# Expert weights that travel with the rows, rows turned two tiles ahead, nine square roots moved to VectorE, and one GELU a tile

## Chip, cores and metric

The kernel runs on one core of a Trainium2 chip. The metric is the device time of an execution in microseconds (us); a kernel's time is the median of its runs.

## The reference

Input x is 4 sequences of 1024 rows of 128 floats (4096 rows). One block with two normed halves is computed, all in float32:

```
x = layernorm(x + silu(ema(x) + x * omega))     # ema: causal convolution along the sequence, per column,
                                                # a sum of two exponentials
logits = x @ router_w.T + router_b              # 8 experts; top 2, softmax over the two
out    = sum over the two experts e of  cw_e * (gelu(x @ w1[e].T + b1[e]) @ w2[e].T + b2[e])
x = layernorm(layernorm(out + x) * ln_w + ln_b) # w1[e]: 512 x 128, w2[e]: 128 x 512, exact gelu
```

A layernorm here has no weights of its own; the inner one of the last line has ln_w and ln_b.

## The kernel before

**First half, by chunks.** There are 16 chunks of 256 rows (`NCH`), numbered a. Columns of x lie on partitions. For a chunk VectorE makes two scans (`scans`), the two exponentials; for the first seven chunks (`HEAD` = 7) TensorE (PE) sums the parts (`sum_v`), for the others ScalarE and VectorE do (`scale_h1`, `mix_v`). Then tanh on ScalarE (`tanh_v`), the product `s` on VectorE (`mix_s`), and `turn_s` on PE, which brings the rows onto partitions, centres them and gives the router's logits. `squares` (ScalarE) sums the squares, the root of the norm is `rs_a`, one power of -0.5 on GpSimd (POOL, L419), and `norm` (VectorE) scales the rows (`x2`, which is `xw[0]`) and the logits. ScalarE copies the rows for the second expert (`second`, into `xw[1]`).

**Routing.** Batches of 2 or 4 blocks of 128 rows (11 batches, 32 blocks) go through `choose` (top two, VectorE), `count` (PE) and `place` (VectorE), which give each row its slot in a table in HBM, sorted by expert. GpSimd scatters each block twice with an indirect DMA (`scatter`, 64 in all, L400): a row has 129 floats, 128 of data and its own number. Expert lists are extended at six points (`append`, phases), so that tiles of 128 slots can start before all rows are routed; `append_rest` closes the lists, and `clear_tail` on the SP queue fills the end of each expert's last tile.

**Second half, by tiles.** 71 tiles of 128 slots (`NSLOT`), numbered n. SP loads the tile's expert's w1 with its bias (`load_w`, 516 floats a partition, from HBM, 5 buffers) and its rows (`load_x`), both three tiles ahead. On PE: `turn_x` (transpose), `up` (4 products), `down` (4 products and a bias product with w2, which stays in SBUF). On ScalarE: `move_x`, `gelu` (four operations of 128 columns, each with its own bias column), `move_y`. GpSimd scatters the tile's 128 results back by row number (`answer`, 71 in all, L409). PE's order for tile n is up(n), turn_x(n+1), down(n-1); ScalarE's is move_x(n+1), gelu(n), move_y(n-1).

**Closes.** For each 256 rows `close(j)` gathers both answers (`load_y`, SP), multiplies each with its weight and adds them to x2 (L921, L926: four operations of VectorE of 128 columns), then both last norms. Their two roots are one power on GpSimd (`rs_d`, L429), which covers one norm of this close and one of the close before. The products are followed by `nmr` and `u` (which wait for the root), `zl`, the statistics, and `ve_d`, for which the next root waits. The weights `wts` come from one tanh over all blocks (`rth`, at tile 36 on ScalarE) and two operations of VectorE. Gathers 0 to 9 need tiles up to 48 answered, the last one all 71.

**Order.** All queues are in order and written out by hand: tables give the tile at which a step of chunk a is taken (`S_AT` for turn_s, `Q_AT` squares, `H_AT`, `T_AT`, `X_AT` second, `C_AT` count, `Y_AT` gathers, `Z_AT`, `R_AT`, `O_AT`, `T0_AT` tails), and `POOL` gives GpSimd's sequence: `A_AT[a]` is the number of scatters ahead of the root of chunk a, `EARLY[k]` lists the answers that stand ahead of scatter k, and `P_AT[j]` is the answer behind which the root of close j comes. The head (up to tile 0) ends on PE with 8 turns of w2 (`turn_w2`, moved by ScalarE in `move_w2`, L507) and 14 warm-up products (`warm`, L602).

## Time and profile before

| | |
|---|---|
| median of 3 runs | 254.57 us (253.44 to 255.09) |
| the profiled execution | 254.04 us, of which the span of the trace is 252.3 |
| mean granted TensorE clock | 0.917 of full |
| busy share of the span | PE 76%, VectorE 57%, ScalarE 63%, GpSimd 67% |
| DMA | 44.44 MB, hardware queue 50.9% of 16 engines, GpSimd's queue 10.0% |

Busy shares are means over stages with different limits. In the rows further down, "idle before" is the time in which an engine did nothing ahead of an instruction, with what ended it; "issue" means that nothing which the profile shows was waited for. In names of rows, POOL is GpSimd, DVE VectorE, ACT ScalarE. A float32 product of PE appears as two records.

### The profile page before, as it was taken

How to read it: one execution, taken by the hardware profiler on the slowest of the kernel's cores; microseconds unless marked ns; L12 is line 12 of the kernel's file. 1: busy time of each engine (PE TensorE's matmuls, PEld its weight loads, DVE VectorE, ACT ScalarE, POOL GpSimd, SP SyncE). 2: the span in 40 equal slices, each digit the busy share in tenths (PEclk: the TensorE clock that was granted, in tenths of full speed). 3: DMA queues.
4: the chain of work that ended last, by engine and by line, in shares of the span. 5: the costliest groups of instructions: out<-in, count | busy, mean ns of one | idle time of the engine just before them, and what ended most of it. 6: DMA issues, size and time to landing. Idle time of an engine off the chain costs nothing.

```text
span 252.3 us, 6294 instructions
## 1 busy us (share of the span) xinstructions
PE 192.8 (76%) x1549; PEld 181.3 (72%) x1549; DVE 143.3 (57%) x652; ACT 158.8 (63%) x642; POOL 169.4 (67%) x192
## 2 busy tenths in 40 slices
PE   2997927979999759989389999999969988940000
PEld 1886917869999749989379989999959877830000
DVE  5689999559666766420593000000077898889820
ACT  3254352299987666577347666777759998964420
POOL 7137857857788878777877777777747767874220
PEclk9999985799999997999979999999999999995555
DMA  4905754446776474766168878777589899633110
GB/s 114 376 34 129 209 160 116 119 126 177 185 216 182 122 212 116 182 176 178 52 193 226 225 219 257 221 219 230 168 271 293 258 281 308 200 117 95 42 42 0
DMA packets 37373, 44.44 MB, mean 176 GB/s; under 512 B 5603, under 2 KB 25323, under 8 KB 37083
## 3 DMA queue, kind: packets, MB, share of 16 engines
q1 hardware_dynamic: 33019, 35.16, 50.9%
q0 software_dynamic: 4320, 8.89, 10.0%
q8 instruction: 14, 0.23, 0.4%
q14 instruction: 20, 0.16, 0.2%
HBM read 31.99 MB, written 12.04 MB: 175 GB/s over the span
## 4 chain that ended last, share of the span: by engine, by line
PE 25%; DMA 16%; DVE 16%; issue 14%; POOL 10%; ACT 8%; SPq 6%; POOLq 1%; ACTq 0%; DVEq 0%
PE bank_z L624 10%; PE bank_y L633 9%; DMA answers<-y_sb,xs 7%; POOL answers L409 6%; DMA xs<-slots_in 5%; DMA x_sb<-in_xT 4%; ACT gt L485 3%; POOL rs_d L429 2%; PE bank_z L602 2%; DVE h L720 2%; POOL slots_in L400 2%; PE bank_x L616 2%; SPq L259 1%; PE bank_s L582 1%; SPq L317 1%
## 5 line engine op out<-in xcount | busy, mean ns | idle before, releaser
L624 PE MATMUL bank_z<-xT_sb,w_now 128*128 128x128 f32 x568 | 80.6, 286 | 7.1 <-ACT xT_sb L478 6.9
L409 POOL DMA_INDIRECT answers<-y_sb,xs x71 | 70.2, 989 | 20.3 <-issue 13.8
L485 ACT ACTIVATE gt<-bank_z,w_now 128x128 f32<-128x128 f32 x284 | 81.3, 382 | 0.1
L633 PE MATMUL bank_y<-w,gt 128*128 x568 | 78.8, 283 | 2.1 <-ACT gt L485 2.1
L400 POOL DMA_INDIRECT slots_in<-xw,slots x64 | 64.1, 1002 | 21.0 <-issue 16.9
L624 PEld LDWEIGHTS bank_z<-xT_sb,w_now 128*128 128x128 f32 x568 | 70.3, 195 | 10.5 <-ACT xT_sb L478 9.6
L633 PEld LDWEIGHTS bank_y<-w,gt 128*128 128x128 f32 x568 | 70.6, 195 | 5.3 <-issue 3.5
L478 ACT ACTIVATE xT_sb<-bank_x 128x128 f32<-128x128 f32 x71 | 19.9, 280 | 37.1 <-PE bank_x L616 36.9
L921 DVE SCALAR_TENSOR_TENSOR z<-yg,wts,xw 128x128 f32<-128x128 f32 x32 | 10.0, 349 | 39.2 <-DMA yg<-answers 37.7
L429 POOL TENSOR_TENSOR rs_d<-ve_d,power 128x4 f32<-128x4 f32 x17 | 18.5, 1089 | 19.2 <-DVE ve_d L959 14.4
L493 ACT ACTIVATE y_sb<-bank_y 128x128 f32<-128x128 f32 x71 | 21.9, 308 | 1.8 <-PE bank_y L635 1.8
L616 PE MATMUL bank_x<-ident,xs 128*128 128x128 f32 x71 | 20.0, 281 | 3.6 <-DMA xs<-slots_in 3.6
L471 ACT ACTIVATE o_sb<-u,nmr,rs_d 128x128 f32<-128x128 f32 x32 | 14.4, 512 | 11.0 <-DVE nmr L931 11.0
L419 POOL TENSOR_TENSOR rs_a<-ss,power 128x2 f32<-128x2 f32 x16 | 11.6, 724 | 12.3 <-ACT sq L457 12.0
L582 PE MATMUL bank_s<-cr,s 128*128 128x136 f32 x64 | 12.4, 300 | 7.2 <-DVE s L736 5.4
L720 DVE TENSOR_TENSOR_SCAN h<-q,h,x_sb 128x256 f32<-128x256 f32 x24 | 16.7, 737 | 0.4 <-PE bank_y L570 0.3
L635 PE MATMUL bank_y<-b_rows,ones 128*128 x71 | 15.7, 221 | 0.0
L582 PEld LDWEIGHTS bank_s<-cr,s 128*128 128x128 f32 x64 | 9.5, 198 | 7.7 <-DVE s L736 5.8
L748 DVE SCALAR_TENSOR_TENSOR logit<-bank_s,rs_a,row_sb 128x8 f32<-128x8 f32 x32 | 5.7, 218 | 14.4 <-POOL rs_a L419 14.4
L457 ACT ACTIVATE sq<-bank_s 128x129 f32<-128x129 f32 x32 | 8.7, 286 | 8.0 <-PE bank_s L582 7.7
L616 PEld LDWEIGHTS bank_x<-ident,xs 128*128 128x128 f32 x71 | 10.3, 145 | 4.2 <-DMA xs<-slots_in 4.2
L501 ACT ACTIVATE sqz<-z 128x129 f32<-128x129 f32 x32 | 9.9, 322 | 1.8 <-DVE z L926 1.7
(139 smaller groups left out, 249.1 us busy)
## 6 DMA issues: line engine op xcount, KB each, us to landing
w_now<-in_w1b SPq DMA_DIRECT2D x71, 258.0 KB
xs<-slots_in SPq DMA_DIRECT2D x71, 64.5 KB
yg<-answers SPq DMA_DIRECT2D x16, 256.0 KB, 3.3
xb<-in_w2n SPq DMA_DIRECT2D x2, 1024.0 KB, 8.2
out<-o_sb SPq DMA_DIRECT2D x16, 128.0 KB, 2.6
x_sb<-in_xT SPq DMA_DIRECT2D x3, 512.0 KB, 8.7
answers<-y_sb,xs POOLq DMA_INDIRECT x71
slots_in<-xw,slots POOLq DMA_INDIRECT x64, 3.4
```

The costliest lines, as they stand in the source:

```text
L400: pool.indirect_dma_start(out=xs_dram, out_offset=bass.IndirectOffsetOnAxis(ap=slots[:, top, t:t + 1], axis=0), in_=xw[top][:, t, :], in_o ...
L409: pool.indirect_dma_start(out=y_dram, out_offset=bass.IndirectOffsetOnAxis(ap=xs[n % XR][:].bitcast(i32)[:, D:D + 1], axis=0), in_=y_sb[n ...
L429: pool.tensor_tensor(rs_d[d % 2][:], ve_d[d % 2][:], power[:], ALU.pow).then_inc(drs_ready, 1)
L478: act.activation(xT_sb[n % 2][:], bank_x[:, n % 4 * P:(n % 4 + 1) * P], ACT.Copy).then_inc(xT_moved, 1)
L485: last = act.activation(gt[n % 2][:, cols], bank_z[n % 2][:, cols], ACT.Gelu, bias=w1_now[n % WR][:, FF + c:FF + c + 1])
L493: act.activation(y_sb[n % YR][:], bank_y[n % 2][:, 0:D], ACT.Copy).then_inc(y_moved, 1)
L582: last = pe.matmul(tiles_s[a % 2][:, i, 1:SW], s[a % 2][:, i * P:(i + 1) * P], cr[:], start=a >= HEAD, stop=True)
L616: pe.transpose(bank_x[:, n % 4 * P:(n % 4 + 1) * P], xs[n % XR][:, 0:D], ident[:]).then_inc(xsT_ready, 1)
L624: last = pe.matmul(bank_z[n % 2][:, cols], w1_now[n % WR][:, cols], xT_sb[n % 2][:], start=True, stop=True)
L633: pe.matmul(yb, gt[n % 2][:, c * P:(c + 1) * P], w2[:, bass.ds(e + c * P, P)], start=(c == 0), stop=False)
L635: pe.matmul(yb, ones[:], b2_rows[:, bass.ds(e, D)], start=False, stop=True).then_inc(y_ready, 1)
L720: dve.tensor_tensor_scan(h[a % 2][:, n, :], q[:, n:n + 1].to_broadcast([P, CH]), xc, first, ALU.mult, ALU.add).then_inc(ready, 1)
```

## The change

- **Weights travel with rows.** A row gets a 130th float, its expert's weight. VectorE takes the difference of the top two logits for each batch in `choose`; ScalarE makes the tanh and the two weights in the new `gate(b)`, for which the batch's first scatter waits. `move_y` multiplies with the weight, so `close` only adds (two operations of 256 columns). `wts` and its tanh at tile 36 go.
- **w1 in SBUF, bias in a freed row.** Rows sum to zero after the norm, so the last of the 128 inputs is minus the sum of the others. New in the head: w1 (2 MB) is loaded once, PE subtracts its last row from the others (`turn_w1`, 8 products of 512 columns with `less`), ScalarE moves it (`move_w1`), and the freed row takes b1; row 127 of the turned tile is a constant one. `load_w` copies 512 floats a partition from SBUF to SBUF, 4 buffers, freed by `up` where it was `gelu`.
- **One GELU** of 512 columns a tile, with no bias operand.
- **Rows turned two tiles ahead**: PE does up(n), turn_x(n+2), down(n-1); ScalarE gelu(n), move_x(n+2), move_y(n-1); three buffers for the turned tile.
- **Nine roots on VectorE**: for chunks 7 to 15 `root` does ten linked operations on 2 columns (a first guess by the bits, three Newton steps). GpSimd keeps chunks 0 to 6.
- **All order tables are new.** Buffers: 35 for rows in place of 37, 3 for gathers in place of 4.

```
-WS = FF + FC
+WS = FF
+L = D - 1
...
-XR, WR, YR, GR, OR = 37, 5, 33, 4, 4
+XR, WR, YR, GR, OR = 35, 4, 33, 3, 4
...
-S_AT = {7: 0, 8: 3, 9: 6, 10: 9, 11: 13, 12: 15, 13: 17, 14: 20, 15: 22}
-Q_AT = {7: 1, 8: 3, 9: 7, 10: 9, 11: 13, 12: 15, 13: 17, 14: 21, 15: 21}
-H_AT = {9: 1, 10: 1, 11: 4, 12: 8, 13: 11, 14: 13, 15: 15}
-T_AT = {8: 1, 9: 4, 10: 5, 11: 11, 12: 12, 13: 14, 14: 16, 15: 18}
-X_AT = {6: 6, 7: 6, 8: 9, 9: 13, 10: 13, 11: 17, 12: 17, 13: 26, 14: 28, 15: 28}
-C_AT = {5: 4, 6: 12, 7: 17, 8: 21, 9: 28, 10: 28}
-WTS_AT = 36
-
-TURN = {1: [0, 1], 2: [2, 3], 3: [4, 5], 4: [6, 7]}
+S_AT = {7: 0, 8: 4, 9: 5, 10: 10, 11: 13, 12: 15, 13: 18, 14: 22, 15: 24}
+Q_AT = {7: 1, 8: 4, 9: 5, 10: 10, 11: 13, 12: 15, 13: 20, 14: 23, 15: 25}
+H_AT = {9: 0, 10: 1, 11: 7, 12: 9, 13: 14, 14: 14, 15: 18}
+T_AT = {8: 0, 9: 3, 10: 7, 11: 10, 12: 13, 13: 14, 14: 18, 15: 22}
+X_AT = {6: 5, 7: 6, 8: 11, 9: 15, 10: 15, 11: 16, 12: 19, 13: 26, 14: 27, 15: 28}
+G_AT = {5: 3, 6: 12, 7: 16, 8: 24, 9: 28, 10: 31}
+C_AT = {5: 4, 6: 11, 7: 17, 8: 23, 9: 25, 10: 28}
+
+TURN1 = {1: [0, 1], 2: [2, 3, 4], 3: [5, 6, 7]}
+TURN = {4: [0, 1, 2, 3], 5: [4, 5, 6, 7]}
...
-Y_AT = [53, 53, 55, 55, 56, 59, 61, 62, 63, 64, 65, 65, 67, 67, 69, 70]
-Z_AT = [55, 56, 57, 59, 60, 61, 63, 64, 65, 67, 68, 70]
-R_AT = [58, 59, 61, 62, 63, 65, 66, 67, 69]
-T0_AT = [27, 32, 32, 33, 35, 35, 35, 36]
-O_AT = {0: 61, 1: 62, 2: 62, 3: 66, 4: 67, 5: 68, 6: 68, 7: 69, 8: 70, 9: 70, 10: 70}
-
-
-
-A_AT = [0, 0, 1, 6, 8, 10, 18, 22, 24, 27, 31, 33, 36, 40, 47, 55]
-EARLY = {22: [0, 1], 24: [2, 3], 25: [4, 5], 30: [6], 31: [7, 8], 32: [9], 35: [10], 36: [11], 37: [12], 52: [13, 14], 56: [15], 57: [16], 61: [17], 63: [18, 19]}
-P_AT = {0: 53, 1: 54, 2: 56, 3: 57, 4: 59, 5: 60, 6: 61, 7: 63, 8: 64, 9: 66, 10: 67, 11: 69, 12: 70, 13: 70}
+Y_AT = [53, 54, 55, 57, 57, 59, 62, 63, 64, 66, 66, 68, 68, 68, 69, 70]
+Z_AT = [54, 56, 57, 59, 60, 62, 64, 66, 67, 69]
+R_AT = [58, 59, 61, 63, 65, 66, 67, 70, 70]
+T0_AT = [29, 31, 31, 31, 33, 34, 36, 36]
+O_AT = {0: 60, 1: 61, 2: 66, 3: 66, 4: 68, 5: 68, 6: 68, 7: 70, 8: 70, 9: 70, 10: 70}
+
+
+
+A_AT = [0, 0, 1, 7, 11, 12, 18]
+EARLY = {21: [0], 22: [1], 24: [2, 3], 26: [4], 27: [5], 28: [6], 29: [7], 31: [8], 32: [9], 33: [10, 11], 37: [12], 39: [13], 40: [14], 43: [15], 45: [16], 46: [17], 47: [18], 51: [19], 54: [20], 56: [21], 57: [22], 60: [23]}
+P_AT = {0: 53, 1: 54, 2: 56, 3: 58, 4: 59, 5: 61, 6: 63, 7: 64, 8: 66, 9: 67, 10: 68, 11: 69, 12: 70, 13: 70, 14: 70}
 POOL = []
 for _n, _s in enumerate([("S", b, k) for b in range(NB) for k in range(TOP * BATCHES[b])]):
-    POOL += [("a", a) for a in range(NCH) if A_AT[a] == _n] + [("y", n) for n in EARLY.get(_n, [])] + [_s]
+    POOL += [("a", a) for a in range(HEAD) if A_AT[a] == _n] + [("y", n) for n in EARLY.get(_n, [])] + [_s]
...
+            halves = [slice(k * E * FF // 2, (k + 1) * E * FF // 2) for k in range(2)]
+            sp.dma_start(w1s[:, halves[0]], w1n[:, halves[0]]).then_inc(w1_in[0], 16)
+            load_x_cols(3)
+            sp.dma_start(w1s[:, halves[1]], w1n[:, halves[1]]).then_inc(w1_in[1], 16)
+            sp.dma_start(w1[L:D, :], b1).then_inc(b1_in, 16)
             for k in range(2):
-                cols = slice(k * E * FF // 2, (k + 1) * E * FF // 2)
-                sp.dma_start(w2s[:, cols], w2n[:, cols]).then_inc(w2_in[k], 16)
-            load_x_cols(3)
+                sp.dma_start(w2s[:, halves[k]], w2n[:, halves[k]]).then_inc(w2_in[k], 16)
...
+                if n == 0:
+                    sp.wait_ge(w1_moved, E)
+                    sp.wait_ge(b1_in, 16)
+                at_least(sp, z_ready, n - WR + 1)
+                sp.dma_start(w1_now[n % WR][:], w1[:, bass.ds(own_w, FF)]).then_inc(w1_now_in[n % WR], 16)
...
+            for x in xT_sb:
+                pool.memset(x[:], 1.0).then_inc(const, 1)
+            pool.wait_ge(const, 4)
+            pool.affine_select(out=less[:], in_=ident[:], compare_op=ALU.not_equal, fill=-1.0, base=-L,
+                               pattern=[[0, P]], channel_multiplier=1).then_inc(const, 1)
...
+                    pool.wait_ge(gate_ready, b + 1)
...
+                if a - 2 < HEAD:
+                    at_least(act, rs_ready, a - 1)
+                else:
+                    act.wait_ge(root_ready, a - 1 - HEAD)
...
+            def gate(b):
+
+                act.wait_ge(rd_ready, b + 1)
+                tiles = slice(MB[b] - BATCHES[b], MB[b])
+                act.activation(rth[:, tiles], rd[:, tiles], ACT.Tanh, scale=0.5).then_inc(rth_ready, 1)
+                act.wait_ge(rth_ready, b + 1)
+                for top, half in ((0, 0.5), (1, -0.5)):
+                    last = act.activation(xw[top][:, tiles, D + 1], rth[:, tiles], ACT.Copy, scale=half, bias=0.5)
+                last.then_inc(gate_ready, 1)
...
-                at_least(act, z_ready, n - 1)
-                act.activation(xT_sb[n % 2][:], bank_x[:, n % 4 * P:(n % 4 + 1) * P], ACT.Copy).then_inc(xT_moved, 1)
+                at_least(act, z_ready, n - 2)
+                act.activation(xT_sb[n % 3][0:L, :], bank_x[0:L, n % 4 * P:(n % 4 + 1) * P], ACT.Copy)\
+                    .then_inc(xT_moved, 1)
 
             def gelu(n):
                 act.wait_ge(z_ready, n + 1)
                 at_least(act, y_ready, n - 1)
-                for c in range(FC):
-                    cols = slice(c * P, (c + 1) * P)
-                    last = act.activation(gt[n % 2][:, cols], bank_z[n % 2][:, cols], ACT.Gelu,
-                                          bias=w1_now[n % WR][:, FF + c:FF + c + 1])
-                last.then_inc(gt_ready, 1)
+                act.activation(gt[n % 2][:], bank_z[n % 2][:], ACT.Gelu).then_inc(gt_ready, 1)
...
-                act.activation(y_sb[n % YR][:], bank_y[n % 2][:, 0:D], ACT.Copy).then_inc(y_moved, 1)
+                act.activation(y_sb[n % YR], bank_y[n % 2][:, 0:D], ACT.Copy, scale=xs[n % XR][:, D + 1:W]).then_inc(y_moved, 1)
...
+            def move_w1(e):
+                act.wait_ge(w1_turned, e + 1)
+                act.activation(w1[0:L, all_of(e)], turned(e)[0:L, :], ACT.Copy).then_inc(w1_moved, 1)
...
+            def turn_w1(e):
+
+                pe.wait_ge(w1_in[e // (E // 2)], 16)
+                pe.wait_ge(const, 10)
+                at_least(pe, w1_moved, e - 2)
+                pe.matmul(turned(e)[:], less[:], w1s[:, all_of(e)], start=True, stop=True).then_inc(w1_turned, 1)
...
+            def root(y, x):
+
+                link(dve.tensor_scalar(y.bitcast(i32), x.bitcast(i32), -0.5, ROOT, ALU.mult, ALU.add))
+                for step in range(3):
+                    link(dve.tensor_tensor(half[:], y, y, ALU.mult))
+                    link(dve.scalar_tensor_tensor(half[:], x, -0.5, half[:], ALU.mult, ALU.mult))
+                    last = dve.scalar_tensor_tensor(y, half[:], 1.5, y, ALU.add, ALU.mult)
+                    if step < 2:
+                        link(last)
+                last.then_inc(root_ready, 1)
+                roots[0] += 1
+                dve.wait_ge(root_ready, roots[0])
+
+            roots = [0]
+
             def norm(a):
-                dve.wait_ge(rs_ready, a + 1)
+                if a < HEAD:
+                    dve.wait_ge(rs_ready, a + 1)
+                else:
+                    dve.wait_ge(ss_ready, a + 1)
+                    root(rs_a[:, a % 2, :], ss[:, a % 2, :])
...
+                dve.tensor_tensor(rd[:, t0:t0 + m], mx[:, t0:t0 + m, 0], mx[:, t0:t0 + m, 1], ALU.subtract)\
+                    .then_inc(rd_ready, 1)
...
-                    src = [yg[j % GR][:, i // 2, i % 2, :] for i in range(4)]
-                    w = [[wts[:, top, 2 * j + k:2 * j + k + 1] for top in range(2)] for k in range(2)]
-                    for k in range(2):
-                        last = dve.scalar_tensor_tensor(z[:, k, 0:D], src[2 * k], w[k][0], x2[:, 2 * j + k, 0:D],
-                                                        ALU.mult, ALU.add)
-                    last.then_inc(za_ready, 1)
+                    dve.tensor_tensor(z[:, :, 0:D], yg[j % GR][:, :, 0, :], x2[:, 2 * j:2 * j + 2, 0:D], ALU.add)\
+                        .then_inc(za_ready, 1)
                     dve.wait_ge(za_ready, j + 1)
-                    for k in range(2):
-                        last = dve.scalar_tensor_tensor(z[:, k, 0:D], src[2 * k + 1], w[k][1], z[:, k, 0:D],
-                                                        ALU.mult, ALU.add)
-                    last.then_inc(z_done, 1)
+                    dve.tensor_tensor(z[:, :, 0:D], yg[j % GR][:, :, 1, :], z[:, :, 0:D], ALU.add).then_inc(z_done, 1)
```

## Rows read from the trace of the kernel before

**Rows 1.** Three stretches: us, busy us (x records) of each engine, PE clock, DMA share, GB/s.
```profile
50.00:126.00 76.00, 64.70 (x564) 62.59 (x564) 44.25 (x210) 56.10 (x234) 58.41 (x62) 0.97 0.59 160
...
150.00:182.00 32.00, 32.00 (x286) 31.45 (x284) 0.00 (x0) 22.94 (x94) 24.39 (x26) 1.00 0.75 217
184.00:224.00 40.00, 34.28 (x277) 30.86 (x276) 34.80 (x151) 35.84 (x159) 27.43 (x27) 1.00 0.84 258
```

**Rows 2.** Groups of GpSimd between 34.6 and 183 us.
```profile
L400 POOL DMA_INDIRECT slots_in<-xw,slots x54 | 53.5, 991 | 16.0 <-issue 14.8 <-ACT xw L464 0.6 <-DVE slots L782 0.5
L409 POOL DMA_INDIRECT answers<-y_sb,xs x53 | 52.0, 982 | 15.7 <-issue 9.9 <-ACT y_sb L493 3.0 <-DMA answers<-y_sb,xs 2.7
```

**Rows 3.** GpSimd in order of time: around answer 0, and answer 48.
```profile
54.70 0.72 POOL L419 TENSOR_TENSOR rs_a<-ss,power 128x2 f32<-128x2 f32 x1 [2.51 <-ACT sq L457]
55.62 1.03 POOL L409 DMA_INDIRECT answers<-y_sb,xs  x1 [0.20 <-issue]
...
176.55 0.96 POOL L409 DMA_INDIRECT answers<-y_sb,xs  x1 [0.30 <-issue]
```

**Rows 4.** GpSimd in order of time, around a root.
```profile
98.21 0.96 POOL L400 DMA_INDIRECT slots_in<-xw,slots  x1 [0.30 <-issue]
99.20 0.72 POOL L419 TENSOR_TENSOR rs_a<-ss,power 128x2 f32<-128x2 f32 x1
100.12 1.03 POOL L400 DMA_INDIRECT slots_in<-xw,slots  x1 [0.20 <-issue]
```

**Rows 5.** In order of time: the warm-up; tiles 0, 31 and 48 copied out.
```profile
41.11 6.07 PE L602 MATMUL bank_z<-ident 128*128 128x128 f32 x28
...
53.12 0.28 ACT L493 ACTIVATE y_sb<-bank_y 128x128 f32<-128x128 f32 x1 [0.23 <-PE bank_y L635]
...
136.73 0.30 ACT L493 ACTIVATE y_sb<-bank_y 128x128 f32<-128x128 f32 x1
...
172.40 0.30 ACT L493 ACTIVATE y_sb<-bank_y 128x128 f32<-128x128 f32 x1
```

**Rows 6.** Waits of PE: in total, times, longest.
```profile
PE bank_s L582 <- DVE s L736: 5.4, 2, 4.0
```

**Rows 7.** Groups of the whole run: GELU, product with ln_w, move of w2.
```profile
L485 ACT ACTIVATE gt<-bank_z,w_now 128x128 f32<-128x128 f32 x284 | 81.3, 382 | 0.1
L945 DVE TENSOR_TENSOR zl<-z,row_sb 128x256 f32<-128x256 f32 x16 | 6.8, 425 | 1.6
L507 ACT ACTIVATE w<-bank_z 128x512 f32<-128x512 f32 x6 | 3.5, 595 | 2.1 <-PE bank_z L609 2.1
```

**Rows 8.** VectorE in order of time: two linked small operations of an append.
```profile
94.66 0.17 DVE L795 TENSOR_TENSOR num<-F 128x8 f32<-128x8 f32 x1
94.86 0.23 DVE L797 TENSOR_TENSOR_SCAN tot<-one_e,tot,num 128x8 f32<-128x8 f32 x1
```

**Rows 9.** Closes in order of time, VectorE and GpSimd.
```profile
183.64 0.62 DVE L921 SCALAR_TENSOR_TENSOR z<-yg,wts,xw 128x128 f32<-128x128 f32 x2 [37.70 <-DMA yg<-answers]
...
214.67 1.10 POOL L429 TENSOR_TENSOR rs_d<-ve_d,power 128x4 f32<-128x4 f32 x1 [1.10 <-DVE ve_d L959]
...
218.33 1.14 POOL L429 TENSOR_TENSOR rs_d<-ve_d,power 128x4 f32<-128x4 f32 x1
...
235.76 1.08 POOL L429 TENSOR_TENSOR rs_d<-ve_d,power 128x4 f32<-128x4 f32 x1 [2.33 <-DVE ve_d L959]
236.27 0.62 DVE L926 SCALAR_TENSOR_TENSOR z<-yg,wts,z 128x128 f32<-128x128 f32 x2
...
239.16 1.01 POOL L429 TENSOR_TENSOR rs_d<-ve_d,power 128x4 f32<-128x4 f32 x1 [2.32 <-DVE ve_d L959]
...
242.08 1.01 POOL L429 TENSOR_TENSOR rs_d<-ve_d,power 128x4 f32<-128x4 f32 x1 [1.91 <-DVE ve_d L959]
```

**Rows 10.** VectorE and GpSimd in order of time: a scan, a DMA beside it.
```profile
81.61 1.38 DVE L720 TENSOR_TENSOR_SCAN h<-q,h,x_sb 128x256 f32<-128x256 f32 x2
...
82.36 1.40 POOL L409 DMA_INDIRECT answers<-y_sb,xs  x1 [0.30 <-issue]
```

More of the change, by code:

```diff
@@ L28 @@
 MAGIC = 1.5 * 2 ** 23
+ROOT = float(0x5f3759df)
 CAP = 2 * NT
@@ L119, in at_least, with ema_moe_kernel @@
         eng.wait_ge(sem, value)
-def ema_moe_kernel(nc, xT, prm, rows, rwT, w1b, w2n, b2, out):
+def ema_moe_kernel(nc, xT, prm, rows, rwT, w1n, b1, w2n, b2, out):
     xs_dram = nc.dram_tensor("slots_in", [NROWS, W], f32).ap()
@@ L513, in head @@
                 tanh_v(i + 1)
+                for b in range(NB):
+                    if CE[b] == i - 2 and b not in G_AT:
+                        gate(b)
+                for e in TURN1.get(i - 1, []):
+                    move_w1(e)
                 for e in TURN.get(i - 1, []):
@@ L526, in _ @@
                 head(i)
+            for b in range(NB):
+                if CE[b] == HEAD - 2 and b not in G_AT:
+                    gate(b)
             move_x(0)
+            move_x(1)
             for n in range(NSLOT):
-                if n + 1 < NSLOT:
-                    move_x(n + 1)
                 gelu(n)
+                if n + 2 < NSLOT:
+                    move_x(n + 2)
                 if n >= 1:
@@ L542, in _ @@
                         second(i - 1)
-                if n == WTS_AT:
-                    act.wait_ge(rd_ready, 1)
-                    act.activation(rth[:], rd[:], ACT.Tanh, scale=0.5).then_inc(rth_ready, 1)
+                for b in G_AT:
+                    if G_AT[b] == n:
+                        gate(b)
                 for j in range(NCH + 2):
@@ L657, in _ @@
                         count(b)
+                for e in TURN1.get(a, []):
+                    turn_w1(e)
                 for e in TURN.get(a, []):
@@ L906, in _ @@
                     .then_inc(xb_ready, 1)
-            weights()
             assert steps[0] == PREP
```

58 lines of the change are left out of this document (31 added, 27 removed).

## The prediction

> **What bounds the kernel now.** The page's first part shows no engine above 76% of the span, so the share of busy time decides nothing; I went by stretches [rows 1]. In the first (50 to 126 us) the routing of the last chunks runs beside tiles 0 to 28. In the second (150 to 182) PE is busy throughout: 286 records at 18 a tile is a tile in 2.01 us, 0.11 us a record. In the third (184 to 224), the closes, VectorE is busy 87% and ScalarE 90%. GpSimd looks idler than these, but the groups of its queue from 34.6 to 183 us show otherwise [rows 2]: 107 indirect DMAs with 105.5 us busy and 31.7 us of gap, 1.28 us each all told, and the gap is nearly all "issue", the next DMA at the door. This queue is full from the head to the first close, and its order decides: the last scatter, then the answers up to number 48, which the first ten gathers need.
>
> Counted through that queue: answer 0 is issued at 55.62, answer 48 at 176.55 [rows 3], 120.93 us for 48 answers, 42 scatters and 8 roots. DMA to DMA is 1.91 us across a root and the DMA behind it is 0.07 longer [rows 4], against 1.28 without one, so a root costs about 0.70. 120.93 less 8 x 0.70 leaves 115.3, or 1.28 a DMA, as the group gives; no other idle is left to explain. From answer 48 to the first product of close 0 are 7.1 us (landing, gather) [rows 3, 9], and 68.7 more to the end of the span.
>
> **The nine roots** leave GpSimd (chunks 7 to 15). Eight lay behind answer 0; the ninth, of chunk 7, lay ahead of it after a wait of 2.51 us for ScalarE [rows 3]. In the new order one more scatter (number 21) stands behind answer 0, so from answer 0 to 48 there are 91 x 1.28 = 116.5 us, 4.4 fewer. The 2.51 us is not won: answer 0 now stands where that wait was, and tile 0 is copied out only at 53.12 [rows 5].
>
> **When answer 0 comes.** That copy ends at 53.4, and the answer follows some 0.5 us later (an estimate; a copy goes to the queue by semaphore), so 53.9 if the head keeps its length. The head gets eight more turns of 512 columns on PE (8 records, 0.9 us each) and eight more moves on ScalarE (0.6 each [rows 7]), and the roots of chunks 3, 4, 5 come 1, 3 and 2 scatters later in GpSimd's queue. PE has waits of 5.4 us for s there, one of 4.0 [rows 6], and turns 0 and 1 stand where turns of w2 stood. What is late next: the norm of chunk 4 waits for scatter 10, which puts VectorE 2 us behind, and ScalarE takes the last four moves behind the tanh of chunk 7. That gives +2 us at the head's end. Against it, the 14 warm-up products took 6.07 us, 28 records of 0.22 us, half the pace of a tile [rows 5]; with PE busier ahead of them they may take half, up to 3 us back. The GELU of tile 0 gives 0.5. Bounds for answer 0: 53.6 to 57; I take 55.2, the two nearly cancelling and answer 1 following with a wait of its own. Answer 48: 55.2 + 116.5 = 171.7, **4.9 us earlier**; bounds 2 to 6.5.
>
> **Is PE in time for it?** Tile 48 is copied out at 172.40 [rows 5], so it must gain 1.5 us or more. From tile 0 to 48 PE took 119.3 us; 48 x 2.01 is 96.5, turn_s and counts some 5 (estimate), so 18 us are stalls. By the code: ScalarE holds move_x behind an operation that waits for a scan; PE waits for s and for the choice of the last batch; SP's queue stands at tile 27 for the tails. Turning two tiles ahead, the shorter GELU and tail clears from tile 29 on each cut some. I take 4 to 8 us of the 18, so GpSimd stays the later one. The matmuls of a tile stay as they are.
>
> **Can VectorE carry the roots?** A root is 10 linked operations; small linked ones start 0.20 us apart [rows 8], so 2.0 us each, 18 in all. VectorE was busy 44.25 of 76 us in that stretch [rows 1]; 62.3 of 76 fits, if with little to spare. Stalls of GpSimd from it: 0 to 4 us; I take 0, as the full queue gives each batch of eight scatters 15 us and more with the answers between.
>
> **GELU.** 81.3 us for 71 tiles is 1.14 a tile; one operation of 512 columns should take what a move does, 0.6 [rows 7]. 38 us of ScalarE's work go, but up to 182 us ScalarE isn't the bound: hidden behind GpSimd. Added there: a pointer scale in move_y (0.1, estimate) and three small operations a batch for the gates, 8 us in all, in the time that came free. The gate is a new wait ahead of a batch's first scatter; behind it stand all later answers. Worst placed is the last, at tile 31: its scatter (number 60) is 63 DMAs behind answer 0, at 55.2 + 80.6 = 135.8, and tile 31 is copied out at 136.73 today [rows 5]. With 2 us of stalls gone the wait is nothing; with none, 1 us. Cost 0, up to 3.
>
> **The closes.** Four products of 128 columns, two pairs of 0.62 us, become two sums of 256 columns, 0.42 each as the product of that width with ln_w [rows 7]: 0.4 us less a close, 6.4 in sum if VectorE were alone. It isn't. A root starts at 235.76 and lasts 1.08, to 236.84; the last z ends at 236.89 [rows 9]. Both end together, so a shorter z only uncovers the root. From a root's end to the next one's start are 2.32 us that don't change, so the pitch is 3.33 to 3.40 (now 3.40). Where two answers lie between two roots, as from 214.67 to 218.33, GpSimd itself makes 3.66; five such intervals before, five in the new order. So 5 x 3.66 + 10 x 3.37 + 2.9 = 54.9, and 1.7 from the first sum to the first root: 56.6 against 58.44 now (183.64 to 242.08). **1.8 us**; bounds 0.5 to 4. Three gather buffers in place of four cost nothing: a gather then goes two closes ahead, 6.8 us, and landing and gather together took 7.1 for close 0, whose answers had still to land.
>
> **Weights from SBUF.** 71 loads of 256 KB read SBUF in place of HBM, four buffers in place of five, freed by up in place of the GELU; each has three tiles, 6 us. No row shows such a copy. From below: 0 to 1 us won at the phase changes. From above: the rival below. I take 0, since no row has PE waiting for a load of w1. Rows of 520 bytes for 516, and the w1 transfers in the head (x's third piece now stands behind 1 MB instead of 2): 0.
>
> **Sum.** Span 252.3 - 4.9 - 1.8 = 245.6, with 1.7 outside it 247.3. The profiled run (254.04) is 0.5 below the median of three (254.57), so **247.8**.
>
> **Rivals.**
> - Head and closes go better: answer 0 at 53.6, closes at 3.3. 6.5 + 4 less, 241 to 244. For it the 18 us of stalls; against it the tie of z and root, and the fixed 1.28. Chance 0.16.
> - VectorE or the gates starve the scatters. 2.0 us come onto a chain of scan, mix, s, squares, root, norm, choose, place for each chunk; if GpSimd loses 4 us by it, 4.9 turns to 1: 251 to 254. Chance 0.13.
> - The port. A DMA issued at 82.36, beside a scan that ran from 81.61, took 1.40 us in place of 0.96 [rows 10]. If every root lengthened one or two DMAs by 0.3 to 0.4: 9 x 1.5 x 0.35 = 4.7 us, the gain: 252. Against it, all of today's scans, chooses and appends together make the mean DMA 0.98 to 0.99 [rows 2]. Chance 0.04. The Trainium skill, "SBUF — State Buffer", on the shared port pair, has a VectorE operation with two SBUF inputs hold the pair for its whole length while GpSimd is blocked, which speaks for this rival; the rows agree for wide operations only.
> - Slower: the copies from SBUF. The DMA engines were 75% busy at 217 GB/s between 150 and 182, 84% at 258 in the closes [rows 1]; loads of w1 (264 KB in 2.01 us, 131 GB/s) are 0.6 of the former. If a packet that reads SBUF takes x times as long, the engines are full at 0.75 (0.6 x + 0.4) = 1, x = 1.55: from there PE waits for weights. At x = 2 a tile takes 2.4 us and 40 tiles 16 us more: 263 after the gain. Against it: scatters and answers read SBUF today. Chance 0.05.
> - The forecast as summed, 244 to 251: 0.62.
>
> **Range.** One per cent, 2.5 us, is about what a measurement of this kernel can tell from no change: bounds 252.0 and 257.1. The low end 241 takes in the first rival, the high end 253 most of the starving; outside are the slow copies and bits of both. Faster 0.84, same 0.10, slower 0.06.
>
> **What would show it.** Answer 0 near 55 and answer 48 near 172, 1.28 us a DMA between, no roots among them; VectorE near 62 us busy in 50 to 126; the GELU 0.6 us; closes 3.35 to 3.40 apart, VectorE waiting 0.3 us for each root; PE's copy of tile 48 before 171. Wrong if GpSimd's gaps name slots or the gate, if answer 0 is past 57, or if PE waits for w1.

## The result: 255.4 us, no faster

| | median | lowest to highest | runs |
|---|---|---|---|
| before | 254.22 us | 252.28 to 255.73 | 20 |
| after | 255.38 us | 253.80 to 258.89 | 20 |

The ratio is 1.0057 (95% interval 1.0029 to 1.0084): within 1%, if anything slower; the forecast was 247.8, the range 241 to 253. Every ratio here leaves out slow runs, those over 1.5% above the fastest of their kernel, while the medians take in all runs. The profiled execution took 255.1 us with a span of 253.3, at a mean granted clock of 0.945.

**GpSimd's queue did what was said, and more.** In order of time, answers 0 and 48, against [rows 3]:

```profile
52.94 1.09 POOL L436 DMA_INDIRECT answers<-y_all,xs  x1 [0.30 <-issue]
...
170.73 0.96 POOL L436 DMA_INDIRECT answers<-y_all,xs  x1 [0.54 <-ACT y_all L530]
```

Its groups from 34.6 to 183 us, against [rows 2]:

```profile
L427 POOL DMA_INDIRECT slots_in<-xw,slots x53 | 52.7, 993 | 17.4 <-issue 14.9 <-DVE slots L865 2.2 <-ACT xw L498 0.3
L436 POOL DMA_INDIRECT answers<-y_all,xs x54 | 52.6, 975 | 20.8 <-issue 9.8 <-ACT y_all L530 8.9 <-DMA answers<-y_all,xs 1.5
```

Answer 48 is 5.8 us earlier than before (forecast 4.9). But the second group has 8.9 us of idle time that ended with a tile copied out, where it had 3.0. Of that, 6.2 us lie between 170 and 183 us, six waits of up to 1.4: up to answer 47 the queue hardly waited for tiles, from answer 48 on it waits for PE. From tile 0 to tile 48 PE took 118.8 us, for 119.3 before. The stretches, against [rows 1], columns as there:

```profile
50.00:126.00 76.00, 66.65 (x598) 64.45 (x598) 65.75 (x336) 48.98 (x167) 57.79 (x60) 1.00 0.57 185
150.00:182.00 32.00, 30.68 (x264) 29.38 (x263) 0.81 (x2) 16.45 (x44) 20.97 (x22) 1.00 0.65 206
184.00:224.00 40.00, 33.47 (x275) 30.95 (x274) 28.20 (x120) 29.12 (x103) 27.25 (x25) 1.00 0.72 226
```

VectorE took the roots (65.75 us busy for 44.25). PE, busy all of 150 to 182 before, now has gaps there. Four tiles copied out (0, 29, 31, 48), against [rows 5]; these end PE's part of a tile:

```profile
51.31 0.37 ACT L530 ACTIVATE y_all<-bank_y,xs 128x128 f32<-128x128 f32 x1 [0.20 <-PE bank_y L694]
...
123.62 0.37 ACT L530 ACTIVATE y_all<-bank_y,xs 128x128 f32<-128x128 f32 x1 [0.29 <-PE bank_y L694]
...
129.54 0.37 ACT L530 ACTIVATE y_all<-bank_y,xs 128x128 f32<-128x128 f32 x1 [0.29 <-PE bank_y L694]
...
170.09 0.37 ACT L530 ACTIVATE y_all<-bank_y,xs 128x128 f32<-128x128 f32 x1 [0.66 <-PE bank_y L694]
```

Tile 29 was at 132.52 before: 8.9 us won. At tile 31 it is 7.2, at tile 48 only 2.3. PE's waits in 126 to 180 us name the loser, and the page's group of `turn_x` shows it for the whole run:

```profile
PE bank_x L675 <- DMA xs<-slots_in: 4.8, 5, 1.6
```

```profile
L675 PE MATMUL bank_x<-ident,xs 128*128 128x128 f32 x71 | 20.4, 287 | 10.5 <-DMA xs<-slots_in 8.9
```

Before, these were 1.4 and 3.6 us: rows come late. Not w1; no row has PE waiting for that.

**SP's queue has no time left.** Ahead of the loads of each tile SP reads the tile's entry in the expert lists (`load_value`, a TENSOR_LOAD). Below are those reads from 126 to 180 us (shortest, median and longest in ns, then first and last start in us) and SP's waits for a w1 buffer in the same stretch, first in the kernel before, then in the change:

```profile
L259 SPq TENSOR_LOAD <-lists x26: 267/273/503, 126.8 to 175.6; - x26
...
SPq L317 <- ACT gt L485: 6.1, 10, 0.7
```

```profile
L274 SPq TENSOR_LOAD <-lists x23: 267/615/1043, 127.9 to 177.9; - x23
...
SPq L338 <- PE bank_z L683: 0.4, 2, 0.2
```

The read takes 0.62 us for 0.27, and the two issues behind it 0.49 and 0.44 (below) for some 0.36 each. From one tile's copy of w1 to the next (tiles 43 to 53) SP takes 2.18 us in the change with next to no waiting; before it took 1.86, of which some 0.4 was waiting for a buffer. A tile of PE that waits for nothing takes 2.01 us, so in the change SP is slower than PE and cannot make up for a stop.

**Then the closes lose more.** SP in order of time (the first gather stands behind the loads of tile 56), the first sum, and GpSimd around the longest interval, against [rows 9]:

```profile
176.00 0.49 SPq L338 DMA_DIRECT2D w_now<-w  x1
176.69 0.44 SPq L346 DMA_DIRECT2D xs<-slots_in  x1
177.44 0.38 SPq L355 DMA_DIRECT2D yg<-answers  x1
...
181.15 0.49 DVE L994 TENSOR_TENSOR z<-yg,xw 128x256 f32<-128x256 f32 x1 [51.93 <-DMA yg<-answers]
...
206.72 1.25 POOL L456 TENSOR_TENSOR rs_d<-ve_d,power 128x4 f32<-128x4 f32 x1
208.16 1.03 POOL L436 DMA_INDIRECT answers<-y_all,xs  x1 [0.20 <-issue]
211.95 1.31 POOL L456 TENSOR_TENSOR rs_d<-ve_d,power 128x4 f32<-128x4 f32 x1 [2.75 <-ACT sqz L538]
```

The gather of close 0 is issued at 177.44, 6.7 us after answer 48; before it was 4.0, in e2 below it is 2.6. The first sum starts at 181.15, 2.5 us earlier than before and 2.4 later than forecast. The roots go from 182.91 to 243.08: sixteen intervals, 60.17 us, against 56.36 before. The first eight took 32.9 (before 28.95), the last eight 27.27 (before 27.41). The miss of the sum is in two terms: span forecast 245.6 + 2.4 (start) + 5.3 (61.93 from first sum to last root, forecast 56.6) = 253.3.

### The profile page after: what moved, and what is told of

Read it like the earlier page. It is cut to its first block, busy times and chain, and to the rows that moved or that the text cites. A ratio compares the mean times of both kernels' runs of the same rounds, so it can differ in the third digit from the quotient of the medians.

```text
span 253.3 us, 6171 instructions
## 1 busy us (share of the span) xinstructions
PE 193.7 (76%) x1565; PEld 178.8 (71%) x1565; DVE 153.0 (60%) x718; ACT 142.7 (56%) x469; POOL 164.8 (65%) x187
## 3 DMA queue, kind: packets, MB, share of 16 engines
q1 hardware_dynamic: 33309, 37.18, 45.9%
## 4 chain that ended last, share of the span: by engine, by line
DVE 32%; SPq 23%; issue 12%; PE 11%; POOL 8%; DMA 7%; ACT 3%; POOLq 0%; ACTq 0%; DVEq 0%
SPq L274 7%; SPq L338 7%; DMA xs<-slots_in 6%; SPq L346 6%; DVE h L782 5%; POOL rs_d L456 4%; PE bank_y L692 4%; POOL slots_in L427 3%; PE bank_z L683 2%; DVE logit L829 2%; DVE xw L831 2%; DVE half L809 1%; DVE half L810 1%; DVE rs_a L811 1%; SPq L355 1%
## 5 line engine op out<-in xcount | busy, mean ns | idle before, releaser
L436 POOL DMA_INDIRECT answers<-y_all,xs x71 | 69.9, 985 | 26.1 <-issue 12.6
L683 PE MATMUL bank_z<-xT_sb,w_now 128*128 128x128 f32 x568 | 78.4, 281 | 0.0
L692 PE MATMUL bank_y<-w,gt 128*128 x568 | 77.3, 279 | 0.0
L692 PEld LDWEIGHTS bank_y<-w,gt 128*128 128x128 f32 x568 | 68.9, 191 | 2.4 <-issue 0.3
L524 ACT ACTIVATE gt<-bank_z 128x512 f32<-128x512 f32 x71 | 42.1, 594 | 24.9 <-PE bank_z L683 22.6
L530 ACT ACTIVATE y_all<-bank_y,xs 128x128 f32<-128x128 f32 x71 | 26.1, 367 | 27.2 <-PE bank_y L694 26.0
L994 DVE TENSOR_TENSOR z<-yg,xw 128x256 f32<-128x256 f32 x16 | 6.9, 431 | 55.8 <-DMA yg<-answers 52.3
L518 ACT ACTIVATE xT_sb<-bank_x 127x128 f32<-127x128 f32 x71 | 19.3, 272 | 7.1 <-PE bank_x L675 6.9
L446 POOL TENSOR_TENSOR rs_a<-ss,power 128x2 f32<-128x2 f32 x7 | 5.5, 780 | 10.0 <-ACT sq L487 9.9
L1008 DVE SCALAR_TENSOR_TENSOR u<-zl,rs_d,xb 128x128 f32<-128x128 f32 x32 | 9.8, 349 | 0.6 <-ACT o_sb L511 0.2
```

The costliest lines, as they stand in the source:

```text
L436: pool.indirect_dma_start(out=y_dram, out_offset=bass.IndirectOffsetOnAxis(ap=xs[n % XR][:].bitcast(i32)[:, D:D + 1], axis=0), in_=y_sb[n ...
L518: act.activation(xT_sb[n % 3][0:L, :], bank_x[0:L, n % 4 * P:(n % 4 + 1) * P], ACT.Copy)\
L524: act.activation(gt[n % 2][:], bank_z[n % 2][:], ACT.Gelu).then_inc(gt_ready, 1)
L530: act.activation(y_sb[n % YR], bank_y[n % 2][:, 0:D], ACT.Copy, scale=xs[n % XR][:, D + 1:W]).then_inc(y_moved, 1)
L683: last = pe.matmul(bank_z[n % 2][:, cols], w1_now[n % WR][:, cols], xT_sb[n % 3][:], start=True, stop=True)
L692: pe.matmul(yb, gt[n % 2][:, c * P:(c + 1) * P], w2[:, bass.ds(e + c * P, P)], start=(c == 0), stop=False)
```

## The experiments

Each "x of before" is the ratio to runs of the kernel before on the same chip, with its 95% interval; the change itself stands at 1.006. e1 to e4, e5 to e8, e9 to e12, e13 to e16, and e17 and e18 shared a chip each. "Less than the change" compares medians of different chips; by the ratios e1 is 1.6% below the change, e2 2.3% and e5 0.6%.

### Why are the rows late? e1, e2, e5, e13

A row's lead is the time from SP's issue of its load to its turn on PE. Four theories: the lead was spent (turning two ahead; w1's four buffers, which hold the rows' load behind them in SP's queue); the copies from SBUF fill the DMA engines; nothing before the closes matters; or the roots. None of them had SP's own time a tile.

**e1**: PE turns n+1 and not n+2, ScalarE moves n+1 ahead of `gelu(n)`, as before.

```
-                if n + 2 < NSLOT:
-                    turn_x(n + 2)
+                if n + 1 < NSLOT:
+                    turn_x(n + 1)
```

> The changed kernel with rows turned one tile ahead again; all else is kept. Theory A (the rows' lead): turning two tiles ahead takes one of the three tiles by which rows are loaded ahead, so PE waits for rows. Then PE's waits for rows between 126 and 180 us (4.8 us ahead of the turn, 6.5 ahead of its weights) fall to what they were before, about 1.5 and 2; tile 48 is copied out 1 to 3 us earlier than 170.09, and the time falls by 1 to 3 us. Theory B (turning two ahead pays, the copies of w1 from SBUF fill the DMA queue and make the rows late): the waits for rows stay above 3 us, PE waits for the moved tile instead, and the time is the same or up to 2 us longer.

252.21 us, 0.990 of before (0.983 to 0.997), 3.2 less than the change. Tile 48 is copied out at 166.12, 4.0 earlier, more than expected; waits for rows in 126 to 180 fell only from 4.8 to 4.2. From SP's issue of a tile's rows to its turn there are now 6.4 us in tiles 6 to 15 (4.0 in the change, 5.95 before), but 3.0 in tiles 43 to 52, as in the change. In between the lead is lost and not won back: from 126 to 180 us SP waits for no buffer at all, its reads take 0.64 us and it needs 2.17 us a tile. A holds in the time and the tiles, not in the size of that wait.

**e2**: one line moved in SP's queue, w1's value read first.

```
-                    load_w(n + ahead)
+                    look(n + ahead)
                     load_x(n + ahead)
+                    load_w(n + ahead)
```

> The changed kernel with SP issuing the rows of tile n+3 ahead of the copy of w1 for tile n+3, where it issued them behind it. Nothing else moves. Theory A (rows are late because their load stands behind the copy of w1, which waits until PE has done the up of tile n-1): rows leave SP a tile (2 us) earlier, PE's waits for rows in 126 to 180 fall from 4.8 and 6.5 us to under 1.5 each, tile 48 is copied out at 166 to 168 in place of 170.09, the first sum of close 0 comes 1 to 2 us earlier than 181.15, and the time falls by 1.5 to 3 us. Theory B (the DMA engines are the limit, by the copies from SBUF): rows are issued earlier but land as much later, waits above 3 us stay, time within 0.5 us of the changed kernel. Theory C (the closes set the end whatever comes first): PE gets earlier, the time stays.

250.66 us, 0.983 (0.977 to 0.989): 4.7 less than the change, the largest gain of any single edit. From issue to turn, mean of tiles 43 to 52: 5.4 us before, 2.95 in the change, 4.2 in e2. Of the 2.95 some 2.2 are the landing, the time from issue until the data are there (median of the page). Tile 48 came at 164.50, the first sum at 175.25, 5.9 us earlier than in the change. B and C fall. A has the direction, but not the sizes: PE's waits for rows in 126 to 180 fell only to 3.4 us, not under 1.5, while tiles, first sum and time gained more than it said. The edit did more than change the order. In the same stretch:

```profile
L274 SPq TENSOR_LOAD <-lists x25: 267/278/982, 127.1 to 179.7; - x25
...
SPq L340 <- PE bank_z L687: 3.7, 7, 0.5
```

The read is back at 0.28 us, and SP has time to spare again: 1.89 us a tile, with waits for the w1 buffer that now come behind the rows. So the swap moved the rows ahead of the wait and freed SP as well, and no run has one without the other. Why the read is long is open. It is long where SP issues the copy from SBUF, then the rows, and then reads (the change, e1, e9); it is short where it reads right behind the copy's issue (e2, e8 and the kernels made from them), and where the copy reads HBM (e5).

**e5**: the copy reads the input in HBM; the folded bias and the subtracted row are left out, the work is the same.

```
-                sp.dma_start(w1_now[n % WR][:], w1[:, bass.ds(own_w, FF)])...
+                sp.dma_start(w1_now[n % WR][:], w1n[:, bass.ds(own_w, FF)])...
```

> The changed kernel with each tile's copy of w1 read from the input in HBM again, where it reads the prepared weights in SBUF; same size, same buffers, same place in SP's queue. The last row is then not the bias and the other rows lack the subtraction, so this leaves out the new folding of the bias; the work of the engines is the same. Theory A (the cost is the order and the lead, not the source): issues take 0.33 us in place of 0.49, so rows leave SP 0.16 us earlier; time 0 to 1 us less than the changed kernel. Theory B (copies from SBUF fill the DMA engines and make rows late): rows land clearly sooner than the median of 2.2 us, PE's waits for rows fall to under 1.5 us in 126 to 180, time 2 us or more less.

253.35 us, 1.000 (0.996 to 1.004), 2.0 less than the change, between the theories. SP in order of time shows what differs:

```profile
167.74 0.33 SPq L338 DMA_DIRECT2D w_now<-in_w1n  x1
168.25 0.33 SPq L346 DMA_DIRECT2D xs<-slots_in  x1
```

An issue takes 0.33 us for the 0.49 and 0.44 above, so 0.27 less a tile, and the read of the list 0.27 for 0.62, another 0.35. The load on the DMA engines speaks against B: SP's queue filled 45.9% of them in the change and 51.2% here, at the same bytes, and rows landed later (3.1 us for 2.2). So the source costs by SP's time, and the copies themselves are lighter. But that time alone is not the whole loss: with SP quick again and the old order, SP waits 11.4 us in 126 to 180 for `up` to free a w1 buffer, with the rows behind it, and tile 48 is copied out at 169.05, 1.0 earlier than in the change (5.6 in e2).

**e13**: e2's edit in the kernel before.

> The kernel before, with SP issuing the rows of tile n+3 ahead of w1 for it. Theory A (the order costs only in the changed kernel, where four buffers, up's release and the second turn took the lead away): time within 0.7 us of the kernel before. Theory B (the order costs in any case): PE's tiles up to 48 end 1 us or more earlier than 172.40 and the time falls by 1 to 3 us.

253.47 us, 0.998 (0.996 to 1.001). The order costs nothing there that can be told, with five buffers for w1 and a lead of 5.4 us: A. (Tile 48 is copied out at 171.31, 1.1 earlier, as B had it, but the time did not follow.)

### What are the roots worth? e4, e7

**e4**: nine roots back on GpSimd, `A_AT = [0, 0, 1, 7, 11, 12, 18, 22, 24, 27, 31, 33, 36, 40, 47, 55]`, `norm` waits for `rs_ready`.

> The changed kernel with the nine roots of chunks 7 to 15 back on GpSimd, at the places (scatters 22 to 55) that they had before; all else is kept. Theory A (GpSimd's queue still sets the time of answer 48): answer 48 comes at about 176.5 in place of 170.73 and the first sum of close 0 3 to 5 us later than 181.15; time longer by 3 to 5 us. Theory B (PE sets the start of the closes now, so the freed GpSimd time is not used): answer 48 at 172 to 174, first sum within 1.5 us of 181.15, time longer by 0 to 1.5 us.

269.34 us, 1.058 (1.050 to 1.065): neither theory. PE's waits in 56 to 150 us:

```profile
PE bank_r L641 <- DVE both L842: 12.7, 3, 5.9
```

PE stands at `count` until the choice of a batch is there, and the choice waits for roots that come in GpSimd's queue behind the answers of the new order (VectorE waits 23.5 us for them in that stretch). The new tables need the early roots; the pair can't be split this way, and 14 us is not the price of nine roots.

**e7**: the kernel before with `root` on VectorE for chunks 7 to 15 and its tables kept.

> The kernel before with nothing but the nine roots of chunks 7 to 15 moved to VectorE as in the change. Theory A (GpSimd's queue alone sets the start of the closes, 0.70 us a root): answer 48 at 171 to 172 in place of 176.55 and the time 3 to 5 us below the kernel before. Theory B (PE was nearly as late as GpSimd: tile 48 copied out at 172.40, so answers wait for copies): answer 48 at 173 to 175, time 0 to 2 us less. Theory C (ten linked operations a root delay the scatters): last scatter later than 139.87, time the same or longer.

258.31 us, 1.020 (1.011 to 1.029): C. A root on VectorE is ten operations 0.195 apart, 1.95 us, as summed. GpSimd's waits in 50 to 145 us:

```profile
POOL slots_in L403 <- DVE slots L807: 4.8, 2, 3.1
POOL slots_in L403 <- ACT xw L470: 3.6, 2, 3.3
POOL answers L412 <- ACT y_sb L499: 3.5, 5, 2.0
```

The 6 us that the queue gained came back as waits: 11.9 us for slots, second rows and tiles, against 1.8 before; the last scatter is at 141.3 for 139.87. So with the old order the move costs 2%. The new order has the last scatter at 138.88; what the roots alone are worth in it no run shows.

### What holds the closes? e3, e6, e8, e9

**e3**: both sums as `scalar_tensor_tensor(yg, 1.0, x2, mult, add)`, 256 columns.

> The changed kernel with the two sums of a close written as scalar-tensor-tensor operations (times 1.0, plus), 256 columns as before; same work. Theory A (the two-input tensor-tensor sum beside GpSimd's root makes the root longer): the root's mean falls from 1.16 us to 1.08 to 1.10 and the pitch of the last closes from 3.47 to 3.40; 16 x 0.07 = 1.1 us less in time. Theory B (the root's length has another cause, such as the four buffers' order or GpSimd's own queue): root 1.15 to 1.18 as before, time the same, or up to 0.5 longer if this form is slower than 0.43 us.

255.57 us, 1.003 (0.998 to 1.007); roots 1.16 to 1.19. The form is not it: B.

**e8** (on e2) and **e9** (on the change): each sum as two operations of 128 columns.

```
+                    for k in range(2):
+                        last = dve.tensor_tensor(z[:, k, 0:D], yg[j % GR][:, k, 0, :], x2[:, 2 * j + k, 0:D], ALU.add)
```

> As rows-first, with each of the two sums of a close as two operations of 128 columns, as before the change. Theory A (a root on GpSimd waits out the VectorE operation that has just begun, so a 256-column sum costs it more than a 128-column one): the root's mean in the last closes falls from 1.17 to about 1.10 us, the pitch from 3.47 to 3.40. But the two sums take 0.2 us more of VectorE. Time 0 to 1 us less than rows-first (250.66). Theory B (the length has another cause): root 1.15 to 1.18, time 0 to 1 us more.

> The changed kernel with each of the two sums of a close as two operations of 128 columns, and nothing else. Theory A (the 256-column sum lengthens the root that starts beside it): root 1.02 to 1.05 us in place of 1.15 to 1.18, pitch of the last closes 3.35 to 3.38 in place of 3.46 to 3.51, the sixteen root intervals together 58 to 59 in place of 60.2, time 1 to 2 us below the changed kernel (253.5 to 254.5). Theory B (the start of the closes and the late tiles set the end): time within 0.5 us of the changed kernel.

The width is it. A late close of the change, then of e8, in order of time:

```profile
233.07 0.43 DVE L994 TENSOR_TENSOR z<-yg,xw 128x256 f32<-128x256 f32 x1
233.22 1.15 POOL L456 TENSOR_TENSOR rs_d<-ve_d,power 128x4 f32<-128x4 f32 x1 [2.31 <-DVE ve_d L1028]
233.54 0.43 DVE L997 TENSOR_TENSOR z<-yg,z 128x256 f32<-128x256 f32 x1
...
236.68 1.15 POOL L456 TENSOR_TENSOR rs_d<-ve_d,power 128x4 f32<-128x4 f32 x1 [2.32 <-DVE ve_d L1028]
```

```profile
227.25 0.49 DVE L999 TENSOR_TENSOR z<-yg,xw 128x128 f32<-128x128 f32 x2
227.39 1.02 POOL L460 TENSOR_TENSOR rs_d<-ve_d,power 128x4 f32<-128x4 f32 x1 [2.32 <-DVE ve_d L1035]
...
230.73 1.02 POOL L460 TENSOR_TENSOR rs_d<-ve_d,power 128x4 f32<-128x4 f32 x1 [2.32 <-DVE ve_d L1035]
```

Root 1.02 for 1.15, pitch 3.34 for 3.46. Each root starts some 0.15 us into a sum, whose first operation then has 0.28 us left at 256 columns and 0.14 at 128. Earlier closes of the change have roots that start 0.02 to 0.03 us into a sum, with 0.40 left: they take 1.30 to 1.31. In the change all these roots end 0.86 to 0.90 us after the sum that they find running; where less than 0.15 is left, the root takes 1.01 to 1.05. The Trainium skill, "SBUF — State Buffer", on the shared port pair, says that of a VectorE operation with two SBUF inputs and a GpSimd operation that reads SBUF, whichever starts first holds the pair and the other blocks fully. The rows agree where the sum is first: the root grows with what is left of it. They differ where the root is first, and there the measurement decides: the sum that starts 0.3 us into it (233.54) takes its usual 0.43 us. In time, e8 is 250.39 (0.990, 0.982 to 0.998) and again, as e16, 249.97 (0.986), e2 250.66 (0.983): the last eight intervals are 26.5 us for 27.3, which these runs do not tell in the time. e9 is 255.52 (1.002, 0.997 to 1.006), its sixteen intervals 60.4 us in place of 58 to 59: two of the last eight are 3.9 and 4.2 us, so with tiles late, the pitch of the last closes is not what the time hangs on. Theory A of e9 is right on the root, wrong on the time.

**e6**: on e2, `XR, WR, YR, GR, OR = 33, 4, 33, 4, 4`.

> As rows-first, with four buffers for gathers in place of three (33 for rows in place of 35). Theory A (in the closes SP stands still at a gather whose buffer the close two before must free, 8 us in all in the rows-first kernel, and rows and weights of the late tiles stand behind it): SP's waits for z fall under 2 us, the tiles from 54 on return to 2.0 to 2.6 us in place of 2.8, the two intervals of roots of 6.0 and 5.8 us shrink to 4, and the time is 2 to 4 us below rows-first, 246.5 to 248.5. Theory B (the tables by tile hold the squares of z behind a late tile's GELU, whatever the buffers): intervals of over 5 us stay, time 250 to 251.

251.24 us, 0.990 (0.986 to 0.993): B; intervals of 4.9 and 5.4 us stay. Three gather buffers cost nothing that can be told (e2, with three, is at 0.983).

### The rest of it, and a faster version: e10, e11, e12, e14 to e18

All with rows first and halved sums.

**e10** turns one tile ahead (the edit of e1). **e11** retimes: `Z_AT` 56, 59, 64, 66, 67, 69 to 55, 58, 63, 65, 66, 68, `R_AT` to `[58, 59, 61, 62, 64, 65, 67, 68, 70]`, gathers 4 and 10 one tile later. **e12** is e11 with rows four tiles ahead and w1 three. **e14** is e12 with one tile ahead.

> Rows first and halved sums, with rows turned one tile ahead instead of two. Theory A (with the load of rows freed, turning two ahead gives nothing, as the moved tile was no bound either): time within 0.7 us of the same kernel with two ahead (250.4). Theory B (two ahead hides ScalarE's move once the rows are in time): tiles at 2.0 us become 2.1 or more, tile 48 copied out 1 to 3 us later than 164.8, time 1 to 2 us longer. Theory C (one ahead leaves the rows one more tile to land, so the late tiles are quicker): root intervals 1 to 2 us shorter in sum, time 1 to 2 us less.

> Rows first and halved sums, with the squares of closes 1, 3, 6, 7, 8 and 9 one tile earlier in ScalarE's order, results 3 to 8 earlier (to tiles 62, 64, 65, 67, 68) and gathers 4 and 10 one tile later in SP's order. Theory A (the middle closes wait because their squares stand behind the GELU of a late tile, and the rows behind a gather): the root interval of 5.7 us falls under 4.3, the sixteen intervals together from 59.5 to 56 to 57.5, time 2 to 3 us below 250.4. Theory B (PE's tiles at 2.4 us in that stage are the bound, tables only choose who waits): the sum of intervals stays within 1 us of 59.5, time 249.5 to 251.

> As the kernel with tables retimed, and rows loaded four tiles ahead while w1 is copied three ahead. Theory A (PE still waits for rows where SP stands at a gather, a store or the tails, 3.3 us between 126 and 180 and more in the closes): waits for rows under 1 us each stretch, time 0.5 to 2 us below the kernel with tables retimed. Theory B (the rest of the waits is at the last phase, where rows can't be loaded before the tails are cleared): the same time within 0.5 us.

> Rows four tiles ahead, halved sums, tables retimed, and rows turned one tile ahead. Theory A (turning two ahead gives nothing once rows are in time): time within 0.7 us of 248.5. Theory B (two ahead hides the move in ScalarE's queue): 1 to 2 us longer, PE waiting for the moved tile. Theory C (ScalarE's move of tile n+2, standing in front of the copy of tile n-1, is what delays results and squares in the closes): 0.7 to 1.5 us less.

e10 249.00 (0.977, 0.971 to 0.983), e11 250.37 (0.983, 0.976 to 0.990), e12 248.49 (0.976, 0.969 to 0.982), e14 248.61 (0.979, 0.977 to 0.981). With rows loaded three tiles ahead, turning one ahead is faster than two: e10 0.977, the kernel with two 0.990 and 0.986 (e8, e16), C. With rows four ahead it makes no difference that these runs tell (e14, e12). Two ahead bought nothing in any pair and cost lead. e11's tables alone: B, the intervals still 60.5 us. e12: PE's waits for rows in 126 to 180 fell to 1.3 us, the intervals to 58.7.

**e15** moves three stores: `O_AT = {0: 62, 1: 63, 2: 66, 3: 67, ...}`; e16 is e8 again beside it; **e17** is e15 again with more rounds, **e18** e17 with four gather buffers.

> Rows four ahead, halved sums, tables retimed, two ahead, and three of the output stores at later tiles of SP's order (0 and 1 two later, 3 one later). Theory A (SP stands 4.8 us at stores whose result ScalarE still owes, with gather 6 behind them, which makes the interval of roots of 6.6 us): that interval falls under 4.5, time 1 to 2 us under 248.5. Theory B (the wait moves to the next entry of the queue): time within 0.7 us of 248.5.

> The kernel with rows first and halved sums once more, for a comparison on one chip. If its ratio to the kernel before is again about 0.985 to 0.99, retimed tables, four ahead and one ahead are worth 1 to 2 us over it; if it comes out at 0.977 like two of them, these edits are worth nothing that can be told.

> The kernel with stores later once more (rows four ahead, halved sums, tables retimed), with more rounds. Every theory has it at 0.970 to 0.980 of the kernel before, 247 to 249 us.

> The same with four gather buffers (33 for rows in place of 35). Theory A (SP's waits of 6.4 us for z, at gathers with three buffers, delay the late tiles' rows and w1, and by them the closes): SP's waits for z under 1 us, the sixteen root intervals under 57, time 0.7 to 2 us less than the same kernel with three. Theory B (with rows four ahead SP's waits are covered): within 0.5 us of it.

e15 247.44 (0.975, 0.970 to 0.980), its longest interval from 6.6 to 5.0; e16 249.97 (0.986, 0.983 to 0.989); e17 248.71 (0.976, 0.971 to 0.981); e18 248.26 (0.976, 0.970 to 0.981). So e15 beats both kernels: 2.4% faster than before (with e17), about 3% than the change; e16 beside it shows 1% of that from rows four ahead and the stores and tables together, apart from each other not told. e10, with only the one-ahead turn on top of rows first and halved sums, cannot be told from it by its ratio. What remains of the 5.0 is the same kind of wait, GpSimd in order of time in e15:

```profile
197.20 1.03 POOL L443 DMA_INDIRECT answers<-y_all,xs  x1 [0.20 <-issue]
199.96 0.95 POOL L443 DMA_INDIRECT answers<-y_all,xs  x1 [1.73 <-ACT y_all L537]
200.94 1.04 POOL L463 TENSOR_TENSOR rs_d<-ve_d,power 128x4 f32<-128x4 f32 x1
```

The root stands behind an answer whose tile is late. No run shows what the roots' places in GpSimd's order cost there; they were not varied.

## Why the prediction was wrong

- "The nine roots" and "When answer 0 comes" held: from answer 0 to 48 are 117.8 us, forecast 116.5, so the price of a DMA, the nine roots gone and the fixed order were right. Answer 0 at 52.94 was better than the lower bound of 53.6: the warm-up took 3.37 us for 6.07, as the text allowed, but the head's other costs did not cancel it, and tile 0 was copied out 1.8 us earlier. Answer 48: 170.73 for 171.7.
- "Is PE in time for it?" **failed**, and the terms behind it rested on it: "Turning two tiles ahead ... cut some. I take 4 to 8 us of the 18, so GpSimd stays the later one." From tile 0 to 48 PE won 0.5 us of those 18, and from answer 48 on GpSimd waits for PE. (Tile 48 was copied out before 171 all the same, at 170.09, because tile 0 was early.) PE had won 8.9 us at tile 29 and gave 6.6 back by tile 48, waiting for rows. Turning two ahead was counted as a gain only, and its other side, that a tile's rows are needed one tile sooner, was not. SP's queue was read at the tails alone, and its time a tile (2.18 us against PE's 2.01) was not counted. With the rows issued first PE wins 5.5 us (e2), with one turned ahead 5.0 (e1). Price, with what hangs on it in the closes: 4.7 us (e2), 3.2 (e1).
- "Weights from SBUF": "each has three tiles, 6 us", "I take 0, since no row has PE waiting for a load of w1." PE never waits for w1, but the copy costs SP time: its issue, the next one and the read of the list together some 0.6 us a tile (e5: 2.0 us of the whole, not counted in the sum). Where SP is quick enough, the copy of tile n+3 waits for up(n-1) and holds the rows behind it (e5, 11.4 us). The load was costed at its own reader and not at what is queued behind it.
- "From answer 48 to the first product of close 0 are 7.1 us": 10.4 in the change, because the gather stands in SP's queue behind the loads of tile 56. In e2 it is 5.5. The first close was tied to one queue, and it hangs on two. These 3.3 us, less the 1.0 by which answer 48 beat its forecast, are the late start of the closes.
- "The closes": "pitch is 3.33 to 3.40", "1.8 us". The last pitches were 3.46 to 3.51; the root was taken as 1.08, and grew to 1.15 and 1.18 beside a wider sum. With halves they were 3.33 to 3.38 (e8), worth 0.85 us in eight closes. The larger part of the miss is in the first eight, 3.95 us more than before; "5 x 3.66" treated GpSimd as the only one that a close shares, where the five such intervals are 3.83 to 4.53. The rows have the root at 211.95 waiting for squares that ScalarE takes behind a late tile; that the tables' tie to late tiles makes most of it is argued, not shown: retiming alone (e11) changed nothing, with rows four ahead and stores later (e15) the first eight took 30.7 for 32.9.
- "Can VectorE carry the roots?" held: 65.75 us busy for 62.3, some 1.95 a root, the last scatter earlier than before. e7 shows that it does not hold with the old tables, a condition that the text did not give. "GELU" held: 0.594 us, hidden; the gate cost nothing that a row shows. "Three gather buffers cost nothing" held (e6).
- Of the rivals, the port in the form given (a root lengthens GpSimd's DMAs) did not come: scatters 993 ns for 991, answers 975 for 982. A lock of that kind shows in the closes. The copies from SBUF did not fill the DMA engines: their share in 150 to 182 fell from 0.75 to 0.65. No rival had the rows' lead; "wrong if PE waits for w1" watched the wrong load, by one entry of a queue.

That the forecast's 247.8 is nearly the time of e15 is not a sign that its sum was right: e15 gets there with an earlier start (first sum at 175.23 for 178.74) and longer closes (intervals of 57.4 us for 54.9).
